# Every 64th chunk of gathered rows is fetched by SyncE, one transfer per row, instead of by GpSimd

### What is the reference?

```python
def _gnn_layer(x, row, col, W, b, g, beta):
    n = x.shape[0]
    neigh = x[col]                                             # gather: 100,000 rows of 1 KB
    agg = jax.ops.segment_sum(neigh, row, num_segments=n)
    deg = jax.ops.segment_sum(jnp.ones((row.shape[0],), x.dtype), row, num_segments=n)
    deg = jnp.maximum(deg, 1.0)[:, None]
    h = (x + agg / deg) @ W.T + b
    ...                                                        # normalise over 256, scale, shift
    return jax.nn.silu(hn)

row, col = (edge_index[0], edge_index[1])
x = _gnn_layer(x, row, col, W0, b0, g0, beta0)
x = _gnn_layer(x, row, col, W1, b1, g1, beta1)
```

### What was edited?

Chunks 63, 127, ... 767 (12 in each layer) leave GpSimd's share. SyncE reads their row numbers from SBUF into registers, 16 at a time, and issues a transfer of one row of 1 KB for each, 128 to a chunk, into a 33rd slot. The 8 batches of a chunk are issued between its waits for other groups: two batches behind the group that releases the 33rd slot, then one behind each of the next six groups, and none behind the last. Before layer 0, SyncE writes the 12 columns of row numbers to HBM and reads them back as 12 rows, since registers are loaded from one partition. VectorE makes two more operations on `slot_row`, and two small rings (`th_ring`, `xlT_ring`) move to other places to make room.

```diff
+FED_EVERY = 64
+FED_CHUNKS = NGA // FED_EVERY
+FED_SLOT = RG * GRP
+FED_GROUPS = FED_EVERY // GRP
+FED_BATCH = 16
...
-        gat = big[:, ring_at:ring_at + RG * GRP * 257].rearrange("p (k c) -> p k c", c=257)
+        gat = big[:, ring_at:ring_at + (FED_SLOT + 1) * 257].rearrange("p (k c) -> p k c", c=257)
...
+        def gathered_by_pool(grp):
+            return GRP - 1 if grp % FED_GROUPS == FED_GROUPS - 1 else GRP
...
+            def feed_rows(l, batch):
+                j, first = divmod(batch * FED_BATCH, P)
+                _, rows = nc.values_load_multi_w_load_instructions(
+                    fed_rows[j:j + 1, first:first + FED_BATCH], [mybir.EngineType.SP], min_val=0, max_val=N - 1, ...)
+                for n in range(FED_BATCH):
+                    p = first + n
+                    sp.dma_start(gat[p:p + 1, FED_SLOT, 0:D], table[l][bass.ds(rows[n], 1), :]).then_inc(s("fed"), 16)
+
+            def feed_behind(l, grp):
+                j, at = divmod(grp + 1, FED_GROUPS)
+                if j < FED_CHUNKS and at < FED_GROUPS - 1:
+                    for batch in (0, 1) if at == 0 else (at + 1,):
+                        feed_rows(l, j * (P // FED_BATCH) + batch)
+
+            def tell_landed(l, grp):
+                slot = grp % RG
+                of_slot = range(slot, NGRP, RG)
+                landed = lambda groups: 16 * sum(gathered_by_pool(g) for g in groups)
+                sp.wait_ge(s(f"gathered{slot}"), landed(range(slot, grp + 1, RG)) + l * landed(of_slot))
+                if gathered_by_pool(grp) < GRP:
+                    sp.wait_ge(s("fed"), 16 * P)
+                    sp.sem_clear(s("fed"))
+                sp.sem_inc(s("landed"), GRP)
+
+            sp.wait_ge(s("dst_ready"), 1)
+            fed_of = s_dst.rearrange("p (g c) -> p g c", c=GRP)[:, FED_GROUPS - 1:FED_GROUPS * FED_CHUNKS:FED_GROUPS, GRP - 1]
+            sp.dma_start(fed_d.rearrange("j p -> p j"), fed_of, allow_slow_non_contiguous=True).then_inc(s("numbers_out"), 16)
+            sp.wait_ge(s("numbers_out"), 16)
+            sp.dma_start(fed_rows, fed_d).then_inc(s("numbers_back"), 16)
+            sp.wait_ge(s("numbers_back"), 16)
+            sp.wait_ge(s("ring_free"), 1)
+            y_all_stored(sp)
+            feed_behind(0, -1)
...
                     tell_landed(0, grp + 1)
                     sp.wait_ge(s("agg_made"), quads_before[grp - first])
                     sp.sem_inc(s("slots_free"), 1)
+                    feed_behind(0, grp)
...
+            feed_behind(1, -1)
             tell_landed(1, 0)
...
                     tell_landed(1, grp + 1)
                     sp.wait_ge(s("agg_made"), quads_before[grp - first])
                     sp.sem_inc(s("slots_free"), 1)
+                    feed_behind(1, grp)
...
-                for k in range(GRP):
+                for k in range(gathered_by_pool(grp)):
                     n = grp * GRP + k
                     pool.indirect_dma_start(...)
...
+            fed_step = chunk_row.bitcast(I32)
+            link(dve.tensor_scalar(fed_step, slot_row, FED_EVERY - 1, None, ALU.bitwise_and))
             link(dve.tensor_scalar(slot_row, slot_row, RG * GRP - 1, None, ALU.bitwise_and))
+            link(dve.scalar_tensor_tensor(out=slot_row, in0=fed_step, scalar=float(FED_EVERY - 1), in1=slot_row, op0=ALU.is_equal, op1=ALU.add))
```

More of the change, by code:

```diff
@@ L351, in gps_kernel @@
         xn_d = nc.dram_tensor("xn_rows", (N, D), F32, kind="Internal").ap().rearrange("(p t) c -> p t c", t=NT)
+        fed_d = nc.dram_tensor("fed_numbers", (FED_CHUNKS, P), I32, kind="Internal").ap()
         mix_d = nc.dram_tensor("mix_rows", (N, D), F32, kind="Internal").ap().rearrange("(p t) c -> p t c", t=NT)
@@ L363, in gps_kernel @@
         ring_at = NT * 257
-        gat = big[:, ring_at:ring_at + RG * GRP * 257].rearrange("p (k c) -> p k c", c=257)
-        hot_at = ring_at + RG * GRP * 257
+        gat = big[:, ring_at:ring_at + (FED_SLOT + 1) * 257].rearrange("p (k c) -> p k c", c=257)
+        hot_at = ring_at + (FED_SLOT + 1) * 257
         onehot = big[:, hot_at:hot_at + RG * GRP * PT].rearrange("p (k c) -> p k c", c=PT)
@@ L405, in gps_kernel @@
         free_end = o
+        fed_rows = arena_a[1:1 + FED_CHUNKS, 2 * NCK * P:2 * NCK * P + P].bitcast(I32)
         away, _ = carve(arena_b, 0, [GRP, PT])
@@ L515, in gps_kernel @@
         xl_ring, o = carve(arena_b, o, [XL_RING, 257], F32, PT)
-        xlT_ring, o = carve(arena_b, o, [2, PT])
+        th_ring, o = carve(arena_b, o, [2, D], F32, PT)
         x_ring, o = carve(arena_b, o, [BASE_RING, D], F32, PT)
@@ L519, in gps_kernel @@
         assert o <= 16 * 257 + 2 * GRP * PT - 2 * D
-        th_ring, o = carve(big, hot_at + RG * GRP * PT, [2, D], F32, PT)
-        assert o <= 2 * NT * 257
+        assert hot_at + RG * GRP * PT <= 2 * NT * 257
         x1_ring, o = carve(arena_a, free_end, [X1_RING, D], F32, PT)
         by_rank, o = carve(arena_a, o, [NT], F32, PT)
+        xlT_ring, o = carve(arena_a, o, [2, PT])
         assert o <= 4750
@@ L665, in _ @@
                 store(k)
-            sp.wait_ge(s("rows_ready"), 1)
+            def feed_rows(l, batch):
+                j, first = divmod(batch * FED_BATCH, P)
+                _, rows = nc.values_load_multi_w_load_instructions(
+                    fed_rows[j:j + 1, first:first + FED_BATCH], [mybir.EngineType.SP], min_val=0, max_val=N - 1,
+                    skip_runtime_bounds_check_because="thirteen bits of a key that hold the number of a row")
+                for n in range(FED_BATCH):
[6 more added lines that the diff above has]
+                        feed_rows(l, j * (P // FED_BATCH) + batch)
             def tell_landed(l, grp):
                 slot = grp % RG
-                per_layer = (NGRP - slot + RG - 1) // RG
-                sp.wait_ge(s(f"gathered{slot}"), (grp // RG + 1 + per_layer * l) * (16 * GRP))
-                sp.sem_inc(s("landed"), GRP)
+                of_slot = range(slot, NGRP, RG)
[4 more added lines that the diff above has]
+                    sp.sem_clear(s("fed"))
+                sp.sem_inc(s("landed"), GRP)
+            sp.wait_ge(s("dst_ready"), 1)
[7 more added lines that the diff above has]
+            feed_behind(0, -1)
+            sp.wait_ge(s("rows_ready"), 1)
             tell_landed(0, 0)
@@ L704, in _ @@
             sp.wait_ge(s("ffn_loaded"), 8 * 16)
+            sp.wait_ge(s("ring_free"), 2)
+            first_rows_stored(sp)
+            feed_behind(1, -1)
             tell_landed(1, 0)
@@ L1386, in load_numbers @@
                     _, slots = nc.values_load_multi_w_load_instructions(
-                        slot_row[0:1, r * ROUND:(r + 1) * ROUND], [mybir.EngineType.PE], min_val=0, max_val=RG * GRP - 1,
-                        skip_runtime_bounds_check_because="five bits of a number")
+                        slot_row[0:1, r * ROUND:(r + 1) * ROUND], [mybir.EngineType.PE], min_val=0, max_val=FED_SLOT,
+                        skip_runtime_bounds_check_because="five bits of a number, plus one where all six are set")
                     _, needs = nc.values_load_multi_w_load_instructions(
```

### Where does the old version spend its time?

One profiled execution on the slowest core, in us unless ns is written; L12 is line 12 of the kernel. 1 busy time (PEld: TensorE's weight loads), 2 busy tenths in 40 slices (PEclk: granted clock), 3 DMA queues, 4 the chain that ended last, 5 costly groups with the idle time before them and its releaser, 6 DMA issues.

```text
span 3147.9 us, 35433 instructions
## 1 busy us (share of the span) xinstructions
PE 2194.4 (70%) x8896; PEld 1603.8 (51%) x8896; DVE 1545.1 (49%) x3712; ACT 1585.9 (50%) x3866; POOL 1525.5 (48%) x1587
## 2 busy tenths in 40 slices
PE   2677668887877777776435547567766766768789
PEld 2564446665655555655323435344544544545558
DVE  8898736666765556554452123233323323434522
ACT  4522357766766666656442434444544544455520
POOL 0000466664665656656635655456645554646300
PEclk9898689988998988987766778788888878889879
DMA  6211233332332333333433332233323332333232
GB/s 169 82 49 33 77 94 99 102 109 84 107 107 85 100 89 104 99 90 94 133 107 92 98 106 86 83 92 107 102 80 101 103 96 86 108 93 112 85 97 74
DMA packets 145154, 300.20 MB, mean 95 GB/s; under 512 B 31588, under 2 KB 89618, under 8 KB 143087
## 3 DMA queue, kind: packets, MB, share of 16 engines
q0 software_dynamic: 75264, 205.62, 22.4%
q10 hardware_dynamic: 52000, 51.21, 5.4%
q1 hardware_dynamic: 17698, 41.13, 4.8%
HBM read 259.44 MB, written 38.40 MB: 95 GB/s over the span
## 4 chain that ended last, share of the span: by engine, by line
PE 28%; DVE 21%; another core or an unknown queue 19%; ACT 17%; issue 11%; ACTq 2%; DVEq 1%; DMA 1%; SPq 0%
PE ps L1407 12%; ACT arena_b L908 6%; ACT whole L910 3%; PE ps L1540 3%; PE ps L1631 3%; DVE arena_a L1708 3%; DVE arena_a L1709 2%; DVE whole L2102 2%; DVE whole L2048 2%; PE ps L1545 2%; PE ps L1426 1%; ACT arena_b L899 1%; PE ps L1524 1%; ACT whole L949 1%
## 5 line engine op out<-in xcount | busy, mean ns | idle before, releaser
L770 POOL DMA_INDIRECT whole<-table,arena_a x1568 | 1518.5, 968 | 1193.8 <-issue 439.2
L1407 PE MATMUL ps<-whole 128*125 x3968 | 1046.9, 416 | 293.2 <-issue 139.0
L1407 PEld LDWEIGHTS ps<-whole 128*125 128x125 f32 x3968 | 803.0, 207 | 491.0 <-issue 359.3
L2048 DVE TENSOR_TENSOR whole<-ps,whole 125x257 f32 (+1 forms) x496 | 210.1, 424 | 1228.3 <-remote 702.1
L908 ACT ACTIVATE arena_b<-iota_row,arena_a 128x125 f32<-128x125 f32 (+1 forms) x1496 | 459.0, 387 | 96.4 <-issue 66.7
L910 ACT ACTIVATE whole<-arena_b,ones 128x1000 f32<-128x1000 f32 (+1 forms) x248 | 279.8, 1128 | 11.1 <-remote 2.4
L1426 PE MATMUL ps<-arena_b,whole 128*125 128x384 f32 x400 | 183.2, 587 | 0.0
L899 ACT ACTIVATE arena_b<-iota_row,arena_a 128x125 bf16<-128x125 f32 x488 | 153.6, 388 | 38.1 <-issue 31.8
L2102 DVE RECIPROCAL whole<-whole 125x512 f32<-125x512 f32 x50 | 167.7, 3354 | 1.7
L1545 PE MATMUL ps<-arena_b,whole 125*128 125x257 f32 x400 | 107.7, 418 | 32.2 <-DVE whole L2251 23.3
L1540 PE MATMUL ps<-arena_b 128*125 128x512 f32 x200 | 130.0, 783 | 0.0
(11 more groups left out here) (431 smaller groups left out, 3142.9 us busy)
## 6 DMA issues: line engine op xcount, KB each, us to landing
whole<-table,arena_a POOLq DMA_INDIRECT x1568
arena_a<-table ACTq DMA_DIRECT2D x100, 125.0 KB
whole<-xn_rows ACTq DMA_DIRECT2D x50, 125.0 KB
mix_rows<-whole ACTq DMA_DIRECT2D x50, 125.0 KB
table<-whole ACTq DMA_DIRECT2D x50, 125.0 KB
arena_b<-in_x_dram ACTq DMA_DIRECT2D x50, 125.0 KB
arena_b<-mix_rows ACTq DMA_DIRECT2D x50, 125.0 KB
x_rows<-whole ACTq DMA_DIRECT2D x50, 125.0 KB
```

Source lines behind the costliest of these rows:

```text
L770: pool.indirect_dma_start(gat[:, GRP * slot + k, 0:D], None, table[l], bass.IndirectOffsetOnAxis(ap=s_dst[:, n:n + 1], axis=0)).then_inc(s ...
L1407: mm = pe.matmul(ps[0:PT, banks[at % len(banks)], 0:width], onehot[:, ROUND * (r % 2) + QS * k + n, :], gat[:, bass.ds(slots[QS * k + n], ...
L2048: dve.tensor_tensor(to, ps[0:PT, banks[at % len(banks)], 0:width].unsqueeze(1), to, ALU.add).then_inc(s("agg_added"), 1)
```

### How long did it take before?

| what | us |
|---|---|
| time, median of 3 (lowest to highest) | 3142.83 (3125.14 to 3148.77) |
| the profiled execution's own time | 3149.94 |
| its span | 3147.9 |
| TensorE busy | 2194.4 (70%) |
| ScalarE busy | 1585.9 (50%) |
| VectorE busy | 1545.1 (49%) |
| GpSimd busy | 1525.5 (48%) |
| gathers (L770), 1568 of them, from 340.7 to 2957.2 | 1518.5 |
| matmuls of the gathered chunks (L1407), 3968 of them | 1046.9 |

### What happened to the run time?

New time over old: 1.2621, so slower.

The changed kernel takes 3933.43 us (3923.56 to 3939.22) against 3145.71 us (3090.61 to 3164.43) for the kernel before: a ratio of 1.2621, 95% interval 1.2573 to 1.267. It is slower by a quarter, far above the range of the forecast. The profiled execution has a span of 3931.9 us.

A forecast was written before the change was run, and what follows sets the result against it. SyncE's in-order feeding was to delay reports by 144 + 170 = 314 us, some 200 us after later groups gave back a third; minus 10 us gain, the kernel ends near 3,330 us, range 3,190 to 3,520 us.

The forecast's parts named there:

- The direction and the place of the cost: Whole kernel: slower by over 1% at chance 0.86, since SyncE issues in order and feeds before reporting TensorE's next group.
- slack in front of freed slots: GpSimd in the layer loops: it waited 621 us for freed slots, so it does not set the pace alone.
- the size of a batch: SyncE's feeding of 16 rows: 3.3 us of register load plus 6.7 us of transfers, 10 us.
- The load: SyncE's register load ahead of each batch's 16 transfers: 3.26 us.
- what a batch of 10 us would cost: Layer loops: 1 us on each of 144 groups, 24 double batches overrunning by 6 to 8 us; 314 us in all.
- give back a third of the delay: Later groups in the loops recover about a third of 314 us, since the ring is then full; some 200 us remain.
- The relief of GpSimd: 24 gathers of 1.25 us leave GpSimd, 30 us; no more than 10 us of that expected at the end.
- lengths of the loops before: 98 groups in some 1,190 us in layer 0 and 1,400 us in layer 1, 12 to 14 us a group.

### Why was the prediction wrong?

**What was right.** The direction and the place of the cost: GpSimd had slack in front of freed slots, and SyncE, which issues in order, pays for the feeding; while it feeds it reports no landed group and frees no slot. This is the main cause of the measured 3933 us against 3146 us: SyncE feeds 192 batches of 13.1 us, nearly one a group and 2,514 us in all, and a group takes 16.8 to 16.9 us where it took 12.9 to 13.8. With the rows fed in one transfer per chunk and the setup, the slot and the moved rings kept, the kernel took 3124.69 us; with SyncE held up 13.2 us a batch by waiting for half as many transfers, it took 3899.01 us. TensorE's wait for SyncE's reports went from 35.5 to 827.7 us, GpSimd's for freed slots from 621 to 1,440 us. The Trainium skill, "Trainium Kernel Development and Optimization", Key Constraints, says that issuing from several engines "only saves the sequencer's issue time"; the trace agrees as far as it goes: GpSimd's busy time fell from 1525.5 to 1497.0 us and with the steps between its gathers it saves 24 x 1.25 = 30 us. This is bought with 2,514 us on SyncE.

**The step that failed: the size of a batch.** The forecast put a batch, the feeding of 16 rows by SyncE, at 10 us, from 16 transfers of 0.4 to 0.45 us and a register load of 3.26 us. It measured 13.1 us. The transfers whose duration was used came from the end of the kernel, after 3060 us, where GpSimd gathers nothing. Undisturbed, the new ones are as quick: rows 0.41 us apart. Right behind the start of a gather they are 1.04 us apart. With the gathers left out from the fifth group of each layer on, a batch took 8.15 us and the kernel 2974.04 us. The two collide by the order of the program: SyncE frees a group's slots, which starts GpSimd's next eight gathers, and begins its batch behind that. The load was sized too high by 2 us (1.14 us for 3.26), which hid part of the error.

**A second, smaller error: what a batch of 10 us would cost.** Two kernels in which SyncE's batches consisted of waiting for a few transfers took 3201.34 us with 7.2 us a batch and 3485.74 us with 10.5 us. The line through the two gives 3,444 us at 10 us, where the forecast had 3,330. By this estimate, from single runs, up to 115 us of the miss are in the loop and some 490 in the batch; 3,444 us would still have been in the forecast's range. The forecast let a single batch of 10 us fit into a group of 12 to 14 us but for 1 us, and let later groups give back a third of the delay. But a group is not all free for feeding: after its report SyncE first waits until TensorE has finished the last quad that reads the group before, 699 us in all after the change, 3.6 us a group. Only then it frees that group's slots and feeds, 192/196 x 13.1 = 12.8 us a group on average. The sum, 16.4 us, is nearly the whole of the 16.8 to 16.9 us that a group takes. This leaves no room in which a later group could give anything back, which is argued from the sum and not tested by a run.

**The relief of GpSimd** by 24 gathers was put at no more than 10 us, since the chain of waits had 19% of landings from an unknown queue. The page of the profile calls this part "another core or an unknown queue", and nothing shows that it is landings. With one transfer per chunk the kernel is 1.0% faster than before (0.5 to 1.6%, 15 to 49 us): if that is the relief, the term was too small, and it changes nothing in the outcome. The forecast's lengths of the loops before, 1,190 and 1,400 us, were rough as well: 97 groups took 1,250 us in layer 0 and 1,335 in layer 1; its 12 to 14 us a group hold.

### What carries over to other kernels?

An engine that looks idle because it only waits and counts may be the one that everything else waits for: before it gets more work, ask how late its next report may be, not how much idle time it has in sum. Take the duration of an instruction from a stretch in which the other engines do what they will do beside it; here the quiet end of the kernel gave a distance of 0.4 us for what took 1.04 us beside the gathers. And handing one gather of 1.25 us to another engine as 128 single transfers takes 8 batches of 13.1 us, over 100 us for 1.25.

### What did the runs show of the hardware that was not expected?

SyncE's instructions stick for about 0.70 us at a time, register moves as well as transfers, in stretches in which it issues one-row transfers by register, one behind the other, while GpSimd issues gathers: row distances of 1.04 us against 0.41 us. This does not come from bytes (gathers of 64-byte rows leave the batch at 13.1 us) and not from SyncE's transfers alone (8.15 us a batch without gathers). It does not come from the gathers alone either: where SyncE waited for each of its transfers, at addresses fixed in the program, 15 of 3,072 instructions lasted over 0.6 us beside the same gathers, against 941 of 9,216. Whether the registers or the close succession of the transfers matter, and which part of a gather does it, stays open. The Trainium skill, "DMA: Bandwidth & Descriptors", SWDGE vs HWDGE vs iDMA, describes transfers issued from SyncE as generated in hardware and free of the interference by which VectorE locks GpSimd out of its descriptor rings. No run here tests that one, but the two ways of issuing are not independent of each other in this trace.

A register load of 16 numbers took SyncE 1.14 us where they are 32 bits wide (L681), and 3.26 us before and 3.52 us after the change where they are 16 bits wide (L682, then L722); no run changes the width alone. And the copy of 12 x 128 numbers of 4 bytes out of SBUF kept SyncE waiting for 10.7 us.
